# Adjacency loads of a graph-attention kernel, moved from SyncE's queue to GpSimd's

## The edit

The loop on SyncE keeps transpositions, score rows, residual rows and stores. GpSimd issues the adjacency loads: the first three as soon as it enters this part, then the load of unit u + 3 whenever `edges` of unit u is made. Its two small operations for a half block (`spread`) are placed between loads. Buffers, sizes and the number of transfers stay.

```diff
@@ -364,17 +364,11 @@
             sp.wait_ge(s_copied, 1)
             sp.dma_start(sd_dram.rearrange("(k h) (t p) -> (h t) k p", p=P, k=4), sd_st).then_inc(sd_stored, 16)
             sp.wait_ge(sd_stored, 16)
-            adj_v = adj.rearrange("(b g p r) (n j) -> b n g p r j", g=GR, r=2, p=P, j=GJ * P)
             adj_t = adj.rearrange("(t p) j -> t p j", p=P)
             xr_v = x.rearrange("(b i p) f -> b p i f", i=IB, p=P)
             xg_v = x.rearrange("(b i p) f -> b p i f", i=GIB, p=P)
             out_v = out.rearrange("(b q i p) f -> b q p i f", i=HB, q=2, p=P)
 
-            def load(u):
-
-                b, ub = divmod(u, UB)
-                sp.dma_start(adj_in[:, u % NADJ], adj_v[b, ub // GR, ub % GR]).then_inc(adj_loaded[u % NADJ], 16)
-
             def turn(u):
 
                 group, g = divmod(u, GR)
@@ -393,14 +387,10 @@
             def fast_loads():
 
                 rows(0)
-                for u in range(NADJ):
-                    load(u)
                 for u in range(UNITS):
                     b, ub = divmod(u, UB)
 
                     sp.wait_ge(edges_made, u + 1)
-                    if u + NADJ < UNITS:
-                        load(u + NADJ)
                     turn(u)
                     if ub == 8:
                         if b + 1 < BLOCKS:
@@ -501,12 +491,32 @@
             takes = fast(pool)
             with pool.If(takes > 0):
 
-                for b in range(BLOCKS):
-                    for q in range(2):
-                        pool.wait_ge(rows_step, b * 19 + 1 + q * 9 + 7)
-                        nc.gpsimd.tensor_tensor(row_var, row_mv[:, :, 1], epsc[:, 0:HB], ALU.add).then_inc(var_made, 1)
-                        pool.wait_ge(var_made, b * 2 + q + 1)
-                        nc.gpsimd.tensor_tensor(row_rstd, row_var, mhalf[:, 0:HB], ALU.pow).then_inc(rows_step, 1)
+                adj_v = adj.rearrange("(b g p r) (n j) -> b n g p r j", g=GR, r=2, p=P, j=GJ * P)
+
+                def load(u):
+
+                    b, ub = divmod(u, UB)
+                    pool.dma_start(adj_in[:, u % NADJ], adj_v[b, ub // GR, ub % GR]).then_inc(adj_loaded[u % NADJ], 16)
+
+                def spread(b, q):
+
+                    pool.wait_ge(rows_step, b * 19 + 1 + q * 9 + 7)
+                    nc.gpsimd.tensor_tensor(row_var, row_mv[:, :, 1], epsc[:, 0:HB], ALU.add).then_inc(var_made, 1)
+                    pool.wait_ge(var_made, b * 2 + q + 1)
+                    nc.gpsimd.tensor_tensor(row_rstd, row_var, mhalf[:, 0:HB], ALU.pow).then_inc(rows_step, 1)
+
+                for u in range(NADJ):
+                    load(u)
+                for u in range(UNITS - NADJ):
+
+                    pool.wait_ge(edges_made, u + 1)
+                    load(u + NADJ)
+                    t = 2 * (u - AHEAD_U)
+                    b, k = divmod(t, NT)
+                    if b > 0 and k in (16, 36):
+                        spread(b - 1, (k - 16) // 20)
+                for q in range(2):
+                    spread(BLOCKS - 1, q)
             with pool.Else():
                 with pool.Fori(0, GBLOCKS) as b:
```

## What the kernel has to compute

```python
h = jnp.maximum(_layernorm(x), 0.0)
h = (h @ W).reshape(n, heads, head_dim)
src = jnp.einsum('nhd,d->nh', h, a[:head_dim, 0])
dst = jnp.einsum('nhd,d->nh', h, a[head_dim:, 0])
e = src[:, :, None] + dst.T[None, :, :]
e = jnp.where(e > 0, e, ALPHA * e)
e = jnp.where(adj[:, None, :] > 0, e, NEG_INF)
attn = jax.nn.softmax(e, axis=-1)
out = jnp.einsum('nhm,mhd->nhd', attn, h).reshape(n, 128)
out = layernorm(out) * gamma + beta
return x + out
```

## Where the time went without the edit

| | |
|---|---|
| time, median of 3 runs | 1718.66 us (1716.12 to 1720.61) |
| time of the profiled execution | 1718.72 us |
| its span | 1717.0 us |
| TensorE matmul busy | 1585.0 us (92%) |
| VectorE busy | 1587.7 us (92%) |
| ScalarE busy | 1445.6 us (84%) |
| GpSimd busy | 83.7 us (5%) |
| DMA, mean rate over the span | 215 GB/s |
| adjacency load, 1 MB, from issue to landing, median | 7.8 us |
| transposition, from issue to landing, median | 7.8 us |

### Its profile

How to read it: one execution, slowest core, us unless ns; L and a number is a source line. 1 busy time by engine, 2 the same in 40 slices (tenths; PEclk the granted TensorE clock), 3 DMA queues, 4 the chain that set the end, 5 groups by cost and what they waited for, 6 DMA issues and landing times. The chain is left out here.

```text
span 1717.0 us, 55837 instructions
## 1 busy us (share of the span) xinstructions
PE 1585.0 (92%) x25159; PEld 1508.7 (88%) x25159; DVE 1587.7 (92%) x2132; ACT 1445.6 (84%) x1476; POOL 83.7 (5%) x81
## 2 busy tenths in 40 slices
PE   6716999999999999999999899999999899999995
PEld 5716899998999899998999899998999899999994
DVE  5687899999999899999999899999999899999996
ACT  4556799888899789997989889998899789898892
POOL 4000000001000000000000000000000000000000
PEclk9867999999999999999999999999999999999998
DMA  4228988999898989999999988999899988988850
GB/s 103 61 77 262 275 215 226 229 259 233 222 236 222 265 209 226 238 256 217 228 237 237 256 203 228 250 242 245 209 245 243 242 200 231 261 209 222 213 151 14
DMA packets 370863, 369.00 MB, mean 215 GB/s; under 512 B 275520, under 2 KB 300992, under 8 KB 370624
## 3 DMA queue, kind: packets, MB, share of 16 engines
q1 hardware_dynamic: 369584, 364.89, 83.4%
q10 hardware_dynamic: 1040, 0.52, 0.1%
HBM read 293.80 MB, written 4.46 MB: 174 GB/s over the span
## 5 line engine op out<-in xcount | busy, mean ns | idle before, releaser
L971 PE MATMUL psum<-weights,maskB 128*128 128x132 f16 (+1 forms) x16384 | 1505.6, 219 | 0.0
L971 PEld LDWEIGHTS psum<-weights,maskB 128*128 128x128 fp8e4 x16384 | 1279.4, 96 | 69.4
L967 PE MATMUL psum<-weights,edge_cols 128*128 128x264 f16 x4096 | 1121.4, 274 | 32.5 <-DVE maskB L727 32.2
L853 ACT ACTIVATE below<-s_first,steep 128x1024 fp8e4<-128x1024 f32 x640 | 678.4, 1140 | 98.3 <-DVE maskB L727 94.7
L853 ACT ACTIVATE below<-hbig,steep 128x1024 fp8e4<-128x1024 f32 x640 | 677.8, 1141 | 74.6 <-DVE maskB L727 71.3
L972 PE MATMUL psum<-weights,maskB 128*128 128x33 f16 x4096 | 739.0, 180 | 0.0
L727 DVE TENSOR_TENSOR maskB<-below,edge_cols 128x2048 uint16<-128x2048 uint16 x512 | 620.7, 1212 | 57.3 <-issue 32.0
L967 PEld LDWEIGHTS psum<-weights,edge_cols 128*128 128x128 fp8e4 x4096 | 401.7, 98 | 37.1 <-DVE maskB L727 35.8
L972 PEld LDWEIGHTS psum<-weights,maskB 128*128 128x128 fp8e4 x4096 | 398.7, 97 | 0.0
L704 DVE TENSOR_SCALAR region<-region 128x2048 uint8<-128x2048 f32 x256 | 312.1, 1220 | 19.9 <-DMA region<-in_adj_dram 19.8
L713 DVE TENSOR_SCALAR below<-s_first,negd 128x1024 uint8<-128x1024 f32 x384 | 273.9, 740 | 0.0
(11 more groups left out here) (84 smaller groups left out, 351.7 us busy)
## 6 DMA issues: line engine op xcount, KB each, us to landing
region<-in_adj_dram SPq DMA_DIRECT2D x256, 1024.0 KB, 7.8
s_first<-sd_scratch SPq DMA_DIRECT2D x4, 2048.0 KB, 10.8
hbig<-sd_scratch SPq DMA_DIRECT2D x4, 2048.0 KB, 10.4
edge_cols<-region SPq DMA_TRANSPOSE x256, 7.8
x_res<-in_x_dram SPq DMA_DIRECT2D x8, 512.0 KB, 7.1
out_dram<-x_res SPq DMA_DIRECT2D x16, 256.0 KB, 3.7
weights<-in_x_dram SPq DMA_DIRECT2D x7, 512.0 KB, 7.2
weights<-in_x_dram ACTq DMA_DIRECT2D x1, 512.0 KB, 4.4
```

Source lines behind the costliest of these rows:

```text
L853: last = nc.scalar.activation(below[:, t % DEEP, h], s_rows[b % 2][:, h], ACT.Sigmoid, bias=steep[:, k:k + 1, h], scale=-STEEP, saturate=F ...
L967: nc.tensor.matmul(acc_u[it][:, ::2], edge_cols[:, group % 2, j, cols], weights_all[:, k, ::2], start=False, stop=False, skip_group_check= ...
L971: nc.tensor.matmul(acc[it][:, h::H], mB, w[:, h:4 * H - 1:H], start=False, stop=False, skip_group_check=True)
```

## A guess before measuring

TensorE was taken to set the pace in the loop, VectorE having 4% slack. At most 32.2 us of mask waits come back (1718.7 - 32.2 = 1686.5 us); counting on 12 us gave 1707 us, range 1690 to 1738.

## On the chip

The kernel now needs 7.2% more time.

The changed kernel takes 1848.33 us (median of 4 runs, 1827.58 to 1880.72) against 1717.9 us before: the ratio is 1.0718, with a 95% interval of 1.0628 to 1.0807. It is slower by about 130 us. The ratio compares fast runs alone and so leaves out the run of 1880.72 us, which was 2.9% above the fastest.

What follows compares the result with a forecast made beforehand.

Steps and rivals of the forecast that it cites:

- TensorE sets the pace and loses time by late masks: In the loop, TensorE is busy 391.78 of 400 us and loses mostly 32.2 us waiting for VectorE's mask before a step.
- loads would come earlier: VectorE waits 19.8 us before the edge test for adjacency loads, queued behind SyncE's waits for TensorE; the change removes that order.
- The change removes both orders: On SyncE's queue loads stand behind its 738.1 us of waits, transpositions behind 1 MB loads; separate queues end both.
- The 32.2 us to be won: TensorE's wait before a step's first matmul, the most that could come back; a bit over a third, 12 us, was counted on.
- the transfers still share the same DMA engines: Loads and transpositions still compete after the change; with other causes of mask waits, this cut the gain from 32.2 to 12 us.
- The way to slower that was named: GpSimd's load preparation stretches VectorE's edge and sign ops by 8%, 69 us; half the slack absorbs 30: 1758 us, chance about one in four.

## Looking back

### Why the prediction was wrong

The main cause of the 130 us: on a queue of their own, adjacency loads run beside transpositions that are late behind the score rows, and keep them late. Two numbers show it. With the loads held back, each until an earlier transposition had landed, in only the five units of a block behind its load of score rows, and everything else as in the change, the kernel took 1754.11 us instead of 1848.33. And the seven later loads of score rows cost 139 us in the changed kernel (1709.33 us without them, when all blocks use the first block's) and 34.7 us in the kernel before (1685.68 without), a difference of 104 us. The rest, some 24 us (1709.33 - 1685.68), is there without them; 14.3 us of it is TensorE's longer wait for the loop's first mask (66.7 against 52.4 us). In the changed kernel GpSimd issues six loads within 18 us there, and the first transpositions run beside them; that this is the reason was not tested.

Step by step:

- That TensorE sets the pace and loses time by late masks was right: of the growth, 86.5 us stand before the first matmul of a step, and they end with VectorE's masks, which wait for transpositions.
- That loads would come earlier was right and small: VectorE's waits for loads fell from 19.8 to 9.6 us.
- The step that failed: "each transposition in turn stands behind a 1 MB load just issued. The change removes both orders." It took the order on one queue for a cost alone, worth up to 32.2 us and likely 12. Transpositions issued beside loads do not get ahead of them. In a kernel of loads and transpositions with no computation, while both queues had work, the queues got one packet in turn, 2351 against 2350 in 24 us, most of 4 KB on the one and of 256 bytes on the other, so that transpositions fell from 763 to 98 packets a us. This alone is not the loss, since a load and a transposition still passed in 4.1 us (twelve pairs in 49.35 us), and the loop needs a pair every 6.1 us. Behind the score rows it was worse: between 1044 and 1072 us of the changed kernel a transposition's packet took 107 ns on average (82.0% of 16 engines' 28 us for 3420 packets), against 18 ns beside loads in the kernel without computation, and loads passed at 22 packets a us, against 98. Why is open, and so is whether it needs GpSimd's way of issuing, since no run issued the loads from ScalarE in the kernel itself. On one queue the longest transposition landed after 14.9 us, on two after 30.5 us.
- The 32.2 us to be won were not the loads' doing in the main: without the later score rows the kernel before has 8.6 us of that wait left, with the order of loads and transpositions as it was. And even without score rows the two queues gave no gain of the forecast's kind: TensorE's wait for masks in the loop is 15.8 us on two queues and 8.6 us on one.
- That the transfers still share the same DMA engines was stated, and the sum set it at a discount on the gain; it became the main loss. Behind 2 MB of score rows transpositions took up to 30.5 us to land, with 7.4 us as the median of the run, and in the one stretch looked at closely (1029 to 1080 us) all engines came to stand idle for 15 us, with the DMA engines moving 92 GB/s.
- The way to slower that was named, VectorE's operations stretched by GpSimd's work, did not happen: the edge test takes 1223 ns against 1220, the signs 744 and 742 against 740 and 737. That a time of 1758 us was given for it, on the right side, was luck: the loss came by another mechanism.

Of the Trainium skill's page DMA: Bandwidth & Descriptors, the section "SWDGE vs HWDGE vs iDMA" says that an engine goes round its internal queues in turn, with a packet as the unit at which it changes. With that rule the transfers without computation agree, at 2351 packets against 2350; the late stretch of the changed kernel (1044 to 1072 us) does not show it, at 3420 packets of transpositions against 609 of loads, and whether every engine had packets of both there is not known. The Trainium skill's page SBUF — State Buffer, section "SBUF: two separate sides", warns that VectorE's two-port operations starve GpSimd's descriptor writing; the changed kernel's trace shows no such delay in the median, since a load lands 7.3 us after its issue against 7.8 before, with VectorE busy 86% of the span. Which of VectorE's operations here are two-port no run shows.

### What to carry to other kernels

Before a stream of transfers goes to a queue of its own, look at the packets of what it will run beside: with work on both queues and no computation, a queue of 256-byte packets beside one of 4 KB packets got one of each in turn, 1/16 of the bytes, and a shared queue may be what protects it. The rates alone would not have told the loss: a load and a transposition passed in 4.1 us on two queues, and the loop needs them every 6.1 us. The bursts told it. Behind 2 MB of score rows a transposition took up to 28.3 us to land on two queues, and up to 14.9 us on one; so look at time to landing there, and not at the median of the run. If the second queue is wanted all the same, hold its transfers back where a burst passes, and only there: the same wait in every unit gave 1824.24 us, in five of 32 it gave 1754.11 us, which is still slower than one queue for all (1717.9 us).

### What the runs showed of the hardware that was not expected

- GpSimd's loads are not slower than SyncE's: twelve of 1 MB in 34.92 us against 34.37 us, with 0.72 us of GpSimd's time for an issue.
- A load cut into rows of 1 KB still went in 4 KB packets: 69632 packets of 2 to 8 KB in the whole run with the cut and without it.
- Loads and transpositions on two queues moved 92 GB/s between 1057 and 1072 us of the changed kernel at a DMA share of 1.27, while with transfers alone, without computation, the same two queues moved 9.64 MB in 24 us, 402 GB/s. A transposition's packets, 18 ns each beside loads there, took 107 ns on average from 1044 to 1072 us of the changed kernel. Why the transfers are so much slower there is open.
- TensorE's granted clock was 0.57 on average in the 15 us from 1057 to 1072 us, in which it did nothing: it fell from 1.00 (2.4 GHz) to 0.50, the lower of its two levels (1.2 GHz). It was still 0.50 from 1074 to 1076 us, with TensorE busy throughout, and 0.96 in the next 2 us. Over the run TensorE's busy time grew by 9.0 us for the same matmuls (1594.0 against 1585.0 us).
